# Expert products weighted four at a time, summed by GpSimd, and the top two found by an eight-largest instruction

**Profile.** The page is one execution under the profiler, slowest core; times in us unless marked ns, Lnnn a source line. Parts: engine busy times, 40 slices in busy tenths (PEclk is TensorE's granted clock), DMA queues, the critical chain, the costliest instruction groups (busy, mean ns, idle before and its releaser), DMA issues.

```text
span 1074.2 us, 32336 instructions
## 1 busy us (share of the span) xinstructions
PE 940.6 (88%) x13088; PEld 687.4 (64%) x13088; DVE 770.7 (72%) x1691; ACT 587.4 (55%) x1068; POOL 459.4 (43%) x573
## 2 busy tenths in 40 slices
PE   2487898999989899898999989898989999998974
PEld 0154577777777677676777767666666666665753
DVE  3376585886768778686885868788787878787723
ACT  1044546555565554656546565565757565656550
POOL 5353435432434333343435464464646465552000
PEclk9998899999999999999999999999999999999985
DMA  8645652332313333133454756757575667666200
GB/s 176 127 87 132 141 129 63 74 77 66 76 38 83 68 75 74 32 83 68 92 131 67 157 102 130 156 119 152 120 150 106 147 116 157 126 133 103 41 16 3
DMA packets 95216, 107.26 MB, mean 100 GB/s; under 512 B 22394, under 2 KB 86972, under 8 KB 95068
## 3 DMA queue, kind: packets, MB, share of 16 engines
q1 hardware_dynamic: 95068, 105.19, 47.6%
HBM read 35.89 MB, written 0.46 MB: 34 GB/s over the span
## 4 chain that ended last, share of the span: by engine, by line
PE 63%; DVE 20%; ACT 8%; issue 5%; SPq 2%; DMA 1%; POOL 0%; POOLq 0%; DVEq 0%; ACTq 0%
PE pO L976 13%; PE pMX L993 12%; PE pST L955 10%; DVE mx L913 6%; PE pFY L1091 5%; PE pKV L1041 5%; PE pFH L1115 5%; PE pKV L1034 5%; DVE mx L904 5%; ACT P L641 3%; DVE rden L807 2%; PE pFY L1058 2%; ACT L641 1%; PE pFY L1095 1%; ACT HR L678 1%
## 5 line engine op out<-in xcount | busy, mean ns | idle before, releaser
L641 ACT ACTIVATE P<-pST 125x448 f32<-125x448 f32 x768 | 396.5, 542 | 379.0 <-PE pST L955 372.2
L913 DVE TENSOR_REDUCE mx<-pMX 112x1 f32<-112x500 f32 x384 | 258.4, 673 | 135.1 <-PE pMX L993 134.6
L993 PE MATMUL pMX<-kop,qmax 104*112 104x500 f16 x768 | 295.0, 394 | 46.9 <-DMA qmax<-qlo 21.5
L955 PE MATMUL pST<-qexp,kop 106*128 106x112 f16 (+1 forms) x3072 | 280.9, 215 | 15.8 <-issue 9.1
L955 PEld LDWEIGHTS pST<-qexp,kop 106*128 106x128 f16 (+1 forms) x3072 | 209.9, 102 | 123.9 <-issue 45.4
L904 DVE TENSOR_REDUCE mx<-pMX 112x1 f32<-112x500 f32 x384 | 255.8, 666 | 29.5 <-PE pMX L993 26.8
L976 PE MATMUL pO<-P,V 125*17 125x112 f32 x6144 | 187.8, 263 | 0.0
L976 PEld LDWEIGHTS pO<-P,V 125*17 125x17 f32 x6144 | 138.2, 98 | 48.0 <-issue 36.1
L551 POOL CAST khi<-kfull 128x500 f16<-128x500 f32 x96 | 58.9, 613 | 246.5 <-ACT kfull L654 246.0
L993 PEld LDWEIGHTS pMX<-kop,qmax 104*112 104x112 f16 x768 | 99.3, 132 | 99.7 <-DVE mx L913 24.0
L553 POOL TENSOR_TENSOR klo<-kfull,khi 128x500 f16<-128x500 f32 x96 | 109.0, 1135 | 7.7
(11 more groups left out here) (143 smaller groups left out, 1120.0 us busy)
## 6 DMA issues: line engine op xcount, KB each, us to landing
C<-in_ctxT SPq DMA_DIRECT2D x32, 750.0 KB, 6.0
kop<-khi SPq DMA_DIRECT2D x192, 125.0 KB
kop<-maskop SPq DMA_DIRECT2D x48, 437.5 KB
kop<-klo SPq DMA_DIRECT2D x96, 125.0 KB
qexp<-qmax SPq DMA_DIRECT2D x32, 182.0 KB
maskin<-in_mask SPq DMA_DIRECT2D x8, 656.2 KB, 5.9
kop<-maskop SPq DMA_DIRECT2D x2, 1312.5 KB
qmax<-qhi SPq DMA_DIRECT2D x128, 7.0 KB
```

The lines of the kernel that those rows point to most:

```text
L641: nc.scalar.activation(P[0:KP, slot, h * 4 * T:(h + 1) * 4 * T], pST[0:KP, h, 0:4 * T], ACT.Exp, scale=EXP_SCALE).then_inc(exp_done, 1)
L913: nc.vector.tensor_reduce(mx[:, s % 2, m // PAIRS, m % PAIRS:m % PAIRS + 1], pMX[0:T, 1, 0:CW], AX.X, ALU.max).then_inc(max_done, 1)
L955: mm = nc.tensor.matmul(pST[0:cols, h, i * T:(i + 1) * T], kop[0:ROWS, b, p, tile * KP:tile * KP + cols], qexp[0:ROWS, b, p, :, :].rearran ...
L993: nc.tensor.matmul(pMX[0:T, m % 2, 0:CW], qmax[0:SHIFT0, st.s % 2, p, :, :].rearrange("r j q -> r (j q)"), kop[0:SHIFT0, st.s % 2, p, c * ...
```

**Timings so far.**

- time, median of 3 runs (lowest to highest): 1080.63 us (1080.12 to 1080.68)
- profiled execution, its own time: 1076.07 us
- its span in the profile: 1074.2 us
- busy: PE, DVE, ACT, POOL: 940.6, 770.7, 587.4, 459.4 us
- granted PE clock, mean: 0.973 of full speed
- chain that ended last, by engine: PE 63%, DVE 20%, ACT 8%, issue 5%, SPq 2%, DMA 1%

**Reference program.**

```python
x = x + tanh(g_xattn[l]) * xattn(layernorm(x), ctx)            # softmax; masked in layer 1
xf = layernorm(x)
s  = softmax(xf @ gate_w)                                      # layer 1: sigmoid(..) * route_scale
top, idx = top_k(s, 2); gate = top / top.sum()                 # two of eight experts
y  = gelu(xf @ w1[e] + b1[e]) @ w2[e] + b2[e]                  # for each e; layer 1 adds a shared expert
x = x + tanh(g_ffn[l]) * sum_e gate[e] * y[e]
```

**Modification.** The expert products use the whole PSUM bank. `y0` and `y1` (experts 0 to 3) fill it with four products of 128 columns, both in slot 10 and ahead of that slot's scores, with one row-maximum product between them; one DVE instruction multiplies all four by their gates into `ysc`. `y2` and `y3` (experts 4 to 7) follow at the ends of slots 1 and 2 of the next step, `yb` (the bias product) at slot 4. GpSimd sums the eight parts in four additions in that odd step, behind its work on the attention output and on the row statistics; DVE joins the sum to the residual in slot 11. The gate is found with `max` (the eight largest, in order) and `match_replace` in place of the all-pairs comparison, without the division by the softmax sum; DVE still divides by the sum of the two. In layer 1 PE also waits for its own `y0` before `y1`, and for `y2` before `y3`.

```diff
@@ fy_uses
     if has_end(s):
-        uses += [(1, "y3", 1), (3, "yb", 1)]
+        uses += [(1, "y2", 0), (2, "y3", 1), (4, "yb", 1)]
...
     if has_f(s):
-        uses += [(7, "gT", 1)] + [(9 + i, f"y{i}", 1) for i in range(3)]
+        uses += [(7, "gT", 1)] + [(10, "y0", 0), (10, "y1", 1)]
...
+def columns_of(e):
+    return slice(D * (e % 4), D * (e % 4 + 1))
@@ POOL, step: after the low and mask parts and the attention output
+                if has_a(s):
+                    pool.wait_ge(statf_done, a_count(s) + 1)
...
+                if has_end(s):
+                    pool.wait_ge(fy_free, upto(fy_uses, s - 1, "y1", True))
+                    apart(pool)
+                    y0, y1 = ysc[:, 0, 0:2, :], ysc[:, 1, 0:2, :]
+                    link(nc.gpsimd.tensor_tensor(y0, y0, ysc[:, 0, 2:4, :], ALU.add))
+                    pool.wait_ge(fy_free, upto(fy_uses, s, "y3", True))
+                    apart(pool)
+                    link(nc.gpsimd.tensor_tensor(y1, y1, ysc[:, 1, 2:4, :], ALU.add))
+                    link(nc.gpsimd.tensor_tensor(y0, y0, y1, ALU.add))
+                    nc.gpsimd.tensor_tensor(acc[:, 1, :], ysc[:, 0, 0, :], ysc[:, 0, 1, :], ALU.add).then_inc(ysum_done, 1)
@@ DVE, from_fy
                     elif use == "yb":
-                        nc.vector.tensor_tensor(acc[:, 0, :], pFY[0:T, 0:D], acc[:, 1, :], ALU.add).then_inc(fy_free, 1)
-                        freed(fy_free, fy_uses, back, use)
-                        nc.vector.scalar_tensor_tensor(out=xg(lambda s: (s - 5) // 2), in0=acc[:, 0, :],
-                                                       scalar=gains[0:T, 2 + l:3 + l], in1=XF[:, :],
-                                                       op0=ALU.mult, op1=ALU.add).then_inc(x_done, 1)
-                    else:
-                        for j, e in enumerate(experts_of(int(use[1]))):
-                            y = pFY[0:T, j * D:(j + 1) * D]
...
-                                ins = nc.vector.scalar_tensor_tensor(out=acc[:, j, :], in0=y, scalar=gate[:, e:e + 1],
-                                                                     in1=acc[:, 1 - j, :], op0=ALU.mult, op1=ALU.add)
+                        nc.vector.scalar_tensor_tensor(out=acc[:, 0, :], in0=pFY[0:T, 0:D], scalar=gains[0:T, 2 + l:3 + l],
+                                                       in1=XF[:, :], op0=ALU.mult, op1=ALU.add).then_inc(fy_free, 1)
+                    elif use in ("y1", "y3"):
+                        k = int(use[1]) // 2
+                        nc.vector.tensor_tensor(ysc[:, k, :, :], pFY[0:T, 0:4 * D].rearrange("t (e d) -> t e d", e=4),
+                                                gate[:, 4 * k:4 * k + 4].unsqueeze(2).broadcast_to([T, 4, D]),
+                                                ALU.mult).then_inc(fy_free, 1)
@@ DVE, shares
-                        nc.vector.tensor_tensor(ggt[:, :, :], pj, pe_, ALU.is_gt)
-                        link(nc.vector.tensor_tensor(geq[:, :, :], pj, pe_, ALU.is_equal))
-                        link(nc.vector.tensor_tensor(gel[:, :, :], geq[:, :, :], before_me[:, :, :], ALU.mult))
+                        link(nc.vector.max(out=top[:, :], in_=p[:, :]))
                     if kt == 3:
-                        link(nc.vector.tensor_tensor(grk[:, :, :], gel[:, :, :], ggt[:, :, :], ALU.add))
-                        link(nc.vector.tensor_reduce(rank[:, :], grk[:, :, :], AX.X, ALU.add))
+                        link(nc.vector.memset(top[:, 2:8], -1.0e30))
+                        link(nc.vector.match_replace(out=rest[:, :], in_to_replace=top[:, :], in_values=p[:, :], imm_value=0.0))
                     if kt == 4:
...
+                        link(nc.vector.tensor_tensor(gden[:, :], top[:, 0:1], top[:, 1:2], ALU.add))
+                        link(nc.vector.tensor_tensor(gsp[:, :], p[:, :], rest[:, :], ALU.subtract))
@@ DVE, step
+                    if has_end(s) and kt == 11:
+                        dve.wait_ge(ysum_done, end_count(s) + 1)
+                        dve.wait_ge(fy_free, upto(fy_uses, s, "yb", True))
+                        g = 2 + layer_of(s - 4)
+                        nc.vector.scalar_tensor_tensor(out=xg((s - 5) // 2), in0=acc[:, 1, :],
+                                                       scalar=gains[0:T, g:g + 1], in1=acc[:, 0, :],
+                                                       op0=ALU.mult, op1=ALU.add).then_inc(x_done, 1)
@@ PE, step
                     weigh(st, kt)
+                    experts = [u[1] for u in fy_uses(s) if u[0] == kt and early(u[1])]
+                    if experts:
+                        small("y0")
+                        if has_m(s):
+                            max_scores(st, MAXES_PER_KT * kt + 1)
+                        small("y1")
                     score_half(st, kt, 0)
...
+                        if l == 1 and i % 2:
+                            pe.wait_ge(fy_ready, upto(fy_uses, s, f"y{i - 1}"))
```

More of the change, by code:

```diff
@@ L190, in links, with pool_links @@
     if has_f(s):
-        n += 9 + (layer_of(s - 3) == 1) + 2
+        n += 6 + 3 * (layer_of(s - 3) == 1)
+    return n
+def pool_links(s):
+    n = 0
+    if has_q(s):
+        n += 2
+    if is_batch(s - 2):
+        n += 1
+    if has_a(s):
+        n += 1
     if has_end(s):
-        n += 2
+        n += 3
     return n
@@ L258, in build @@
         bvm = sb("bvm", [128, LAYERS, 2, 2, S])
-        ones = sb("ones", [128, T])
-        before_me = sb("before_me", [T, NE, NE])
         mhalf = sb("mhalf", [T, 1])
@@ L301, in build @@
         rden = sb("rden", [128, 2 * T])
-        ON0 = sb("ON0", [128, 2 * T])
         ON = sb("ON", [128, 2, 2, 2, S])
@@ L306, in build @@
         xnfT = sb("xnfT", [128, T])
+        ones = xnfT
         lg = sb("lg", [T, NE])
         lmax, lneg = sb("lmax", [T, 1]), sb("lneg", [T, 1])
-        ge, gse = sb("ge", [T, NE]), sb("gse", [T, 1])
+        ge = sb("ge", [T, NE])
         g1, g2 = sb("g1", [T, NE]), sb("g2", [T, NE])
         gp = sb("gp", [T, NE])
-        ggt, geq, gel, grk = (sb(n, [T, NE, NE]) for n in ("ggt", "geq", "gel", "grk"))
-        rank, gsp = sb("rank", [T, NE]), sb("gsp", [T, NE])
+        top, rest = sb("top", [T, 8]), sb("rest", [T, NE])
+        gsp = sb("gsp", [T, NE])
         gden, grd = sb("gden", [T, 1]), sb("grd", [T, 1])
@@ L317, in build @@
         HR = sb("HR", [128, E0 * F0C, T])
+        ysc = sb("ysc", [T, 2, 4, D])
         acc = sb("acc", [T, 2, D])
@@ L359, in build @@
         logit_done, gexp_done, gate_done = sem("logit_done"), sem("gexp_done"), sem("gate_done")
+        ysum_done = sem("ysum_done")
         gelu_done = sem("gelu_done")
@@ L374, in groups, with xg @@
             return lambda s: sum(f(t) for t in range(-1, s))
-        q_count, a_count, f_count = groups(has_q), groups(has_a), groups(has_f)
+        q_count, a_count, f_count, end_count = groups(has_q), groups(has_a), groups(has_f), groups(has_end)
         mask_count = groups(lambda t: has_q(t) and t + 1 >= B)
+        def xg(g):
+            return X[:, D * (g % G):D * (g % G + 1)]
         maskraw_count = groups(has_mask)
@@ L518, in _ @@
             nc.gpsimd.memset(sel[:, :], 0.0).then_inc(init_p, 1)
-            nc.gpsimd.memset(before_me[:, :, :], 1.0).then_inc(init_p, 1)
             nc.gpsimd.memset(mhalf[:, :], -0.5).then_inc(init_p, 1)
             nc.gpsimd.memset(keep[:, :], 1.0).then_inc(init_p, 1)
-            pool.wait_ge(init_p, 11)
+            pool.wait_ge(init_p, 10)
             for m in (ident, ident16):
@@ L529, in _, with links_before @@
                                     pattern=[[-32, 4], [0, 32]], channel_multiplier=1).then_inc(init_p, 1)
[L530 to L539, removed]
+            def links_before(s):
+                return sum(pool_links(t) for t in range(-1, s))
             def low_part(st, c):
@@ L564, in step, with link @@
                 s = st.s
+                linked = [0]
+                def link(ins):
+                    linked[0] += 1
+                    ins.then_inc(pool_link, 1)
+                    pool.wait_ge(pool_link, links_before(s) + linked[0])
                 if has_q(s):
-                    pool.wait_ge(statq_done, st.at(lambda s: q_count(s) + 1))
+                    pool.wait_ge(statq_done, q_count(s) + 1)
                     apart(pool)
[L568 to L571, removed]
+                    link(nc.gpsimd.tensor_scalar(veq[:, :], mvq[:, 1:2], EPS, None, ALU.add))
+                    link(nc.gpsimd.tensor_tensor(rsq[:, :], veq[:, :], mhalf[:, :], ALU.pow))
                     if s + 1 >= B:
-                        pool.wait_ge(keep_done, st.at(lambda s: mask_count(s) + 1))
+                        pool.wait_ge(keep_done, mask_count(s) + 1)
+                        apart(pool)
                     nc.gpsimd.tensor_tensor(rkq[:, :], rsq[:, :], keep[:, :], ALU.mult).then_inc(rstdq_done, 1)
@@ L579, in step @@
                 if is_batch(s - 2):
-                    l, n = layer_of(s - 2), 2 * has_q(s) + 1
```

(111 more changed lines are left out.)

62 lines of the change are left out of this document (removed).

**Effect.** Change in run time: -2.7%.

The changed kernel takes 1049.97 us (median of 4 runs, 1045.44 to 1058.33) against 1080.38 us (1079.79 to 1080.68) for the kernel before on the same chip: a ratio of 0.9728, 95% interval 0.9659 to 0.9797. The profiled execution is the longest of the first four, 1058.33 us with a span of 1056.5 us.

A forecast was written before the change was run, and what follows sets the result against it. PE was taken to bound the kernel where the change acts, busy 88% of the span. Terms: 1080.6 - 20 (layer 0) - 6 (layer 1) - 5 (VectorE) + 2 (end) = 1052 us, range 1038 to 1069.

The forecast's parts named there:

- The cause that it named: Around the Gelu: expert products fill PE's idle wait for ACT, 20 us in layer 0 and 6 us in layer 1.
- the first term: Layer 0, from slot 9's end through slot 10 and two products: 10.1 us to 7.6, eight times, 20 us less.
- VectorE's term: Wide reads and shorter top-two search relieve VectorE by 38 us; only row-maximum waits are on PE's path: 5 us gained.
- The end: Last step: GpSimd's four additions and VectorE's join lengthen the kernel's end by 2 us.
- The strongest way to slower: Odd steps: GpSimd's additions delay the context split, PE waits 2.6 us 16 times, about 1094 us; slower had chance 0.06.

**Why the prediction was right, and which of its terms were off.**

The prediction said that the kernel falls from 1080.6 to 1052 us because expert products fill PE's wait around the Gelu (20 us in layer 0, 6 in layer 1); that VectorE's shorter list counts for 5 us; that GpSimd's additions fit into its slack; and that the end grows by 2 us. The time was 1049.97 us, and 1053.29 in a second set of runs.

**The cause that it named is real, but it works only together with VectorE's shorter list.** PE bounds the kernel, and it idled while ACT ran the Gelu and its two table loads. With the first four experts' products in slot 10 ahead of its scores, the wait for the Gelu fell from 17.7 to 8.9 us in layer 0 and from 8.2 to 0.7 in layer 1. With those products put back at the ends of slots 9 and 10, and all else of the change kept, the kernel took 1080.44 us: all of the 27 us are lost. With them in slot 10 but behind the scores it took 1119.35 us, PE waiting up to 4.5 us a group for the exponential behind the Gelu. So the main cause of the gain is that PE computes these products in time in which it would wait for ACT, while VectorE reads them fast enough not to hold PE up elsewhere.

**The size of the first term was too large.** It was put at 2.5 us for a group in layer 0, 10.1 us to 7.6. The group read went from 9.95 to 7.08 us, but that one held a stretch of half clock before, in which one pair of products took 2.77 us in place of 1.96, and the prediction took it for the common case. From Gelu to Gelu, groups went from 65.4 us, or 66.4 with such a stretch, to 63.8, so 1.6 or 2.6. Only three of the eight stretches of layer 0 had a mean granted clock of 0.97, the others 1.00; the change removes all three. Layer 0 gave 15.8 us and layer 1 5.3. These hold VectorE's share as well, so 21.1 us stand against a forecast of 31.

**The step that failed is VectorE's term.** The prediction counted VectorE's relief at 38 us of busy time (36 were measured, 770.7 to 734.3) and gave it 5 us of the time, since "only waits for the row maxima are on PE's path". For the search for the top two that holds: with the old search put back the kernel took 1055.53 us, 2.2 us more, within the spread of the runs. For the wide read and GpSimd's additions it doesn't: with the four additions on VectorE in slot 11 it took 1078.45 us, and with the products taken out one expert at a time, four in a row, and no additions on GpSimd 1073.09 us, both in the new order and with the same short wait for the Gelu. VectorE's list is on PE's path at two places. One is where the products are read, since PE's row-maximum products use two banks and so run at most two ahead of VectorE: with the four reads in a row, PE's waits for the first maximum of a slot rose from 17.0 to 31.2 us in all. The other is the end of the odd step, where PE needs the closed maxima for the next scores: with the additions on VectorE there, a new wait of 13.7 us stood. VectorE sits idle 31% of the span, but not there. In layer 1 both kernels also had stretches of half clock, of about 1.4 us each, in three of five groups.

So the 27 us are no sum of parts. With the short search in all of them, the new order with narrow reads in a row is worth 8 us, the wide read and GpSimd's additions with the first four products back at the ends of slots 9 and 10 nothing, and both together 27. The prediction's working takes VectorE to keep pace in the new order, which is so only with both.

**That the sum came out so close is in part luck.** The groups gave 21 us in place of 31, and yet the medians fell by 27 to 30. The profiled execution of the kernel before (1076.07 us) was quicker than its median of 1080.6, and those of the changed kernel (1058.33 and 1053.09 us) were not: their spans lie 18 and 23 us below its 1074.2. Where the executions at the medians lose or gain the rest isn't shown.

**The end was put at +2 us, for the additions and VectorE's join in the last step.** From the last Gelu to the end the kernel took 16.0 us before and 14.1 us after: the join waits 0.35 us for GpSimd, but two wide reads, with a wait of PE of 0.85 us each, replace four rounds in which PE waited 0.8 to 0.9 us for VectorE to read the bank. The stretch ahead of the last Gelu grew from 28.7 to 32.0 us, with the granted clock at half for the last 42 us of the kernel where it was for 35 before (of which 7 stood apart). With the old search put back, and PE's work the same, that stretch took 28.2 us at a mean granted clock of 0.68 in place of 0.56, so its growth goes with the clock and not with the additions.

**The strongest way to slower did not come.** It had GpSimd's additions hold up the context split, for a time of 1094 us. They take 2.6 us a group as forecast and stand ahead of the split, but no wait of PE for the split appears behind the lead-in, and groups do not grow.

Open: the first four runs of the changed kernel differ by 13 us among themselves, and the two profiles by 5 us of lead-in. What the new order gives with the reads of before, each two behind their products, was not tried, nor was the old order in full with VectorE's shorter list.

**What to carry to other kernels.**

When one engine must run a long piece that others depend on (here 3.3 us of Gelu between two table loads of 1.28 us), look in the bounding engine's list for work that does not need the end of that piece, and place it exactly ahead of the first instruction that does; the end of the same slot, behind that instruction, cost 66 us here. Then check what reads that work out: an engine with idle time on average (VectorE, 31% of the span) can still be full at the place where you add to it. Take each part out of the finished change, too, before you call one the gain; three of four parts here cost 20 to 27 us each when taken out of a gain of 27, the fourth 2.

**What the runs showed of the hardware that was not expected.**

VectorE instructions with two SBUF inputs took longer when a GpSimd instruction was running. The join to the residual takes 0.34 to 0.35 us in the three of its 16 instances in which GpSimd is idle, all in the last 61 us, and 0.84 to 0.85 us in the other 13. VectorE and then GpSimd in the profile of the changed kernel (start, length, instruction):

```profile
342.91 0.85 DVE L925 SCALAR_TENSOR_TENSOR X<-acc,gains 112x128 f32<-112x128 f32 x1
...
1054.13 0.35 DVE L925 SCALAR_TENSOR_TENSOR X<-acc,gains 112x128 f32<-112x128 f32 x1 [0.35 <-POOL acc L626]
```

```profile
342.47 1.14 POOL L644 TENSOR_TENSOR Clo<-C,Chi 128x500 f16<-128x500 f32 x1
```

It starts during GpSimd's subtraction and ends 0.15 us behind it (343.76 and 343.61 us), and so do all of the 13. The 8-column subtraction of the new search, also with two SBUF inputs, takes 0.57 us in the 14 instances that start during a GpSimd conversion, and 0.17 us in the last two, where GpSimd is idle. The Trainium skill states in "SBUF — State Buffer", section "SBUF: two separate sides", that such a VectorE operation and a GpSimd operation that reads SBUF lock each other out of a shared pair of ports for a whole instruction; the trace agrees. GpSimd's work is thus not quite free for VectorE: it took back 0.4 us of VectorE's time a group from the shorter search.

Long idle time of PE was followed by the half clock: in the kernel with the products behind the scores, 4.46 us of idle PE are followed by score products of 0.56 us for four in place of 0.36, and the mean granted clock is below 1.00 in all eight stretches of layer 0. Behind the 2.2 us waits of the kernel before it fell in three of eight, and behind the 1.1 us waits of the changed kernel in none.
